# Rounding and clipping of quantised weights moved from the quantise stage into the latent attention stage

## The diff under test

The latent stage now also loads the raw weights again, in eight groups, into buffers of the finished search. In each of the last eight rounds VectorE rounds one group, and ScalarE clips the group of the round before it in two activations (the last group after the rounds). The search gets two slots after each half round. The scales of the last group are chosen in a slot of the rounds. The quantise stage keeps the scaling (one VectorE operation from the stored levels), the turns and the halves. The search's buffers stay allocated through it.

```diff
@@ -229,6 +229,17 @@
         self.differed = st.sem("ss_differed")
         self.squared = st.sem("ss_squared")
         self.summed = st.sem("ss_summed")
+        self.raw_loaded = [st.sem(f"ss_raw_loaded{k}") for k in range(2)]
+        self.rounded = st.sem("ss_rounded")
+        self.lifted = st.sem("ss_lifted")
+        self.levelled = st.sem("ss_levelled")
+        flat = lambda tile: tile[:].rearrange("p a n -> p (a n)")
+        self.raw = (flat(self.wt), flat(self.unit))
+        self.loose = flat(self.below)[:, 0:4 * GL].bitcast(I8).rearrange("p (k n) -> p k n", k=2)
+        self.lift = flat(self.halves).bitcast(BF16)
+        self.levels = flat(self.error)[:, 0:4 * GL].bitcast(I8).rearrange("p (g n) -> p g n", n=2 * GL)
+        self.inverse = self.base
+        self.LEVELS = GROUPS // 2
 
     def use(self, *banks):
 
@@ -393,8 +404,37 @@
             self.build_unit(dve, g + 1)
         if at == 7 and g + 1 < self.GROUPS:
             self.take_low(dve, g + 1)
-        if at == 12 and 1 <= g < self.GROUPS:
+        if at == 12 and 1 <= g <= self.GROUPS:
             self.choose(dve, g - 1)
+
+    def load_raw(self, sp, g):
+
+        if g == 0:
+            sp.wait_ge(self.summed, self.STEPS)
+        wait(sp, self.rounded, g - 1)
+        sp.dma_start(self.raw[g % 2], self.weights[:, g * 2 * self.GL:(g + 1) * 2 * self.GL]
+                     ).then_inc(self.raw_loaded[g % 2], 16)
+
+    def round_raw(self, dve, g):
+
+        nc, at = self.nc, slice(g * 2 * self.GB, (g + 1) * 2 * self.GB)
+        if g == 0:
+            self.chain.done(nc.vector.reciprocal(self.inverse[:], self.scales[:]))
+        dve.wait_ge(self.raw_loaded[g % 2], 16 * (g // 2 + 1))
+        wait(dve, self.lifted, g - 1)
+        nc.vector.tensor_tensor(self.blocks(self.loose[:, g % 2, :]), self.blocks(self.raw[g % 2]),
+                                self.inverse[:, at].unsqueeze(2).broadcast_to([P, 2 * self.GB, BLOCK]),
+                                ALU.mult).then_inc(self.rounded, 1)
+
+    def clip_levels(self, act, g):
+
+        nc = self.nc
+        act.wait_ge(self.rounded, g + 1)
+        wait(act, self.levelled, g)
+        nc.scalar.activation(self.lift, self.loose[:, g % 2, :], ACT.Relu, bias=QMAX).then_inc(self.lifted, 1)
+        act.wait_ge(self.lifted, g + 1)
+        nc.scalar.activation(self.levels[:, g, :], self.lift, ACT.Relu, scale=-1.0,
+                             bias=2.0 * QMAX).then_inc(self.levelled, 1)
 
     def choose(self, dve, g):
 
@@ -1322,10 +1362,10 @@
         out_mm = st.sem("lat_out_mm")
         x_ready = st.sem("lat_x_ready")
         SCORES, SHARED, PV, TURNED = 0, 2, 3, 4
-        FIRST_SLOTS, ROUND_SLOTS = 4, (1, 2)
+        FIRST_SLOTS, ROUND_SLOTS = 4, (2, 2)
         GROUP = 4
...
@@ -1334,6 +1374,7 @@
                         if 0 <= s + ahead < H:
                             run(s + ahead)
                     fill(slots)
+                late(s - (H + 3 - search.LEVELS))
 
         with nc.Block() as block:
 
@@ -1343,6 +1384,8 @@
                 sp.dma_start(tables[:], w["rope"]).then_inc(loaded, 16)
                 sp.dma_start(w_kr[:], w["W_kr"]).then_inc(loaded, 16)
                 search.rest(search.sp_slot, sp)
+                for g in range(search.LEVELS):
+                    search.load_raw(sp, g)
 
             @block.gpsimd
@@ -1458,17 +1501,22 @@
                     nc.scalar.activation(probs_t[:, h % 2, 0:2, :].rearrange("p m n -> p (m n)"), psum[:, TURNED, :],
                                          ACT.Copy).then_inc(copied_a, 1)
 
+                def clip(g):
+                    if g >= 1:
+                        search.clip_levels(act, g - 1)
+
                 def copy_lat(h):
                     wait(act, out_mm, upto(h // GROUP - 2, OT))
                     act.wait_ge(pv_mm, upto(h))
                     nc.scalar.activation(lat_t[:, h % (2 * GROUP), :], psum[:, PV, 0:OWN],
                                          ACT.Copy).then_inc(lat_copied, 1)
 
-                rounds(lambda k: search.slots(search.act_slot, act, k),
+                rounds(lambda k: search.slots(search.act_slot, act, k), clip,
                        ((lambda h: copy_projection(h, 0), 3), (lambda h: copy_projection(h, 1), 2),
                         (copy, 0)),
                        ((exponentials, 1), (copy_lat, -1)))
                 search.rest(search.act_slot, act)
+                search.clip_levels(act, search.LEVELS - 1)
 
             @block.vector
             def _(dve):
@@ -1506,6 +1554,10 @@
                     nc.vector.tensor_copy(probs_t[:, h % 2, 2:4, :].rearrange("p m n -> p (m n)"),
                                           psum[:, TURNED + 1, :]).then_inc(copied_v, 1)
 
+                def round_raw(g):
+                    if g >= 0:
+                        search.round_raw(dve, g)
+
                 def take(h):
                     thresholds.take(dve, 1)
 
@@ -1519,11 +1571,10 @@
                         nc.vector.scalar_tensor_tensor(x_res[:, t, :], psum[:, SHARED, :], gates[:, 1:2], x_res[:, t, :],
                                                        ALU.mult, ALU.add).then_inc(x_ready, 1)
 
-                rounds(lambda k: search.slots(search.dve_slot, dve, k),
+                rounds(lambda k: search.slots(search.dve_slot, dve, k), round_raw,
                        ((maxima, 1), (copy, 0), (take, 0)), ((normalise, 1), (add_out, -2), (take, 0)))
                 search.rest(search.dve_slot, dve)
                 dve.wait_ge(x_ready, H // GROUP * OT)
-                search.choose(dve, search.GROUPS - 1)
 
...
@@ -1602,7 +1653,7 @@
     return last
 
 
...
@@ -1612,18 +1663,11 @@
     QUADS = GL // 512
     RING = 3
     BANKS_USED = 4
-    POOL_SCALED = (2, 4, 6)
     with Stage(nc) as st:
-        wt = st.sbuf("qw_w", [P, GROUPS, GL])
-        level = st.sbuf("qw_level", [P, RING, GL], I8)
-        clipped = st.sbuf("qw_clipped", [P, RING, GL], BF16)
-        rscale = st.sbuf("qw_rscale", [P, GROUPS * GB])
-        loaded = [st.sem(f"qw_loaded{g}") for g in range(GROUPS)]
+        wt = st.sbuf("qw_w", [P, RING, GL])
+        negative = st.sbuf("qw_negative", [P, GROUPS * GB])
         own = st.sem("qw_own")
-        rounded = st.sem("qw_rounded")
-        clipped_ready = st.sem("qw_clipped_ready")
-        scaled_v = st.sem("qw_scaled_v")
...
@@ -1649,23 +1686,6 @@
 
         with nc.Block() as block:
 
-            @block.sync
-            def _(sp):
-                sp.dma_start(wt[:, 0, :], weight[:, 0:GL]).then_inc(loaded[0], 16)
-                for g in range(1, GROUPS):
-                    sp.dma_start(wt[:, g, :], weight[:, g * GL:(g + 1) * GL]).then_inc(loaded[g], 16)
-
-            @block.gpsimd
-            def _(pool):
-                for g in range(GROUPS):
-                    pool.wait_ge(rounded, g + 1)
-                    wait(pool, scaled_v, by_dve(g - RING) if g >= RING else 0)
-                    nc.gpsimd.tensor_scalar(clipped[:, g % RING, :], level[:, g % RING, :], QMAX, -QMAX,
-                                            ALU.min, ALU.max).then_inc(clipped_ready, 1)
-                    if g in POOL_SCALED:
-                        pool.wait_ge(clipped_ready, g + 1)
-                        scale(nc.gpsimd, g, scaled_p)
-
             @block.scalar
             def _(act):
                 for n in range(GROUPS * QUADS):
@@ -1675,15 +1695,13 @@
             @block.vector
             def _(dve):
                 chain = Chain(dve, own)
-                chain.done(nc.vector.reciprocal(rscale[:], scales))
-
-                def round_levels(g):
-                    if g >= GROUPS:
-                        return
-                    dve.wait_ge(loaded[g], 16)
-                    wait(dve, clipped_ready, g - RING + 1)
...
-                    nc.vector.tensor_tensor(blocks(level[:, g % RING, :]), blocks(wt[:, g, :]), wide(rscale[:, some(g)]),
-                                            ALU.mult).then_inc(rounded, 1)
+                chain.done(nc.vector.tensor_scalar(negative[:], search.scales[:], -1.0, None, ALU.mult))
+
+                def scale(g):
+                    wait(dve, turned, (g - RING + 1) * QUADS)
+                    nc.vector.scalar_tensor_tensor(blocks(wt[:, g % RING, :]), blocks(search.levels[:, g, :]), QMAX,
+                                                   wide(negative[:, some(g)]), ALU.subtract,
+                                                   ALU.mult).then_inc(scaled, 1)
 
                 def take_low(g):
...
@@ -1692,13 +1710,10 @@
                         nc.vector.tensor_tensor(place(1, g, q), bank_of(n), place(0, g, q),
                                                 ALU.subtract).then_inc(low_copied, 1)
 
-                round_levels(0)
-                round_levels(1)
+                scale(0)
                 for g in range(GROUPS):
-                    if g not in POOL_SCALED:
-                        dve.wait_ge(clipped_ready, g + 1)
```

(36 more changed lines are left out.)

## The program it belongs to

```python
SHRINKS = np.linspace(0.4, 1.0, 16); QMAX = 15
def mse_quant_dequant(w):                       # blocks of 64 along the input dimension
    wb = w.reshape(O, I // 64, 64)
    base = jnp.maximum(jnp.max(jnp.abs(wb), -1, keepdims=True), 1e-08) / QMAX
    for s in SHRINKS:
        scale = base * s
        deq = jnp.clip(jnp.round(wb / scale), -QMAX, QMAX) * scale
        err = jnp.sum((deq - wb) ** 2, axis=-1, keepdims=True)
        ...                                     # keep the scale of the smallest error
    return (jnp.clip(jnp.round(wb / best_scale), -QMAX, QMAX) * best_scale).reshape(O, I)
h = jnp.maximum(x @ quantised(w_fc).T, 0.0)     # w_fc: 2048 x 512
return (h * h) @ quantised(w_proj).T            # w_proj: 512 x 2048
...
# latent attention, 16 heads: q_r, k_r, then
scores = jnp.einsum('bhsr,bhlr->bhsl', q_r, k_r)
attn = jax.nn.softmax(scores, axis=-1)
ctx_c = jnp.einsum('bhsl,bld->bhsd', attn, kv_rope)
```

## Where the time went without the edit

| | before |
|---|---|
| median of 3 runs | 1376.63 us (1372.39 to 1380.13) |
| profiled execution, its own time | 1370.15 us |
| its span, slowest core | 1368.4 us (other cores from 1344.3) |
| PE busy | 939.8 us, 69% |
| DVE busy | 936.0 us, 68% |
| ACT busy | 639.1 us, 47% |
| POOL busy | 436.8 us, 32% |

### Its profile

The page is one execution under the profiler, slowest core; times in us unless marked ns, Lnnn a source line. Parts: engine busy times, 40 slices in busy tenths (PEclk is TensorE's granted clock), DMA queues, the critical chain, the costliest instruction groups (busy, mean ns, idle before and its releaser), DMA issues. The chain is left out here.

```text
span 1368.4 us, 15695 instructions; the slowest of 8 cores (1344.3 to 1368.4 us)
## 1 busy us (share of the span) xinstructions
PE 939.8 (69%) x5224; PEld 471.4 (34%) x5224; DVE 936.0 (68%) x1500; ACT 639.1 (47%) x1225; POOL 436.8 (32%) x376
## 2 busy tenths in 40 slices
PE   1558787975456577766998677889344868567557
PEld 0223334342222122223632234445234633245224
DVE  4556665367686699999487668677597877449630
ACT  2347753463564366656287445433023338524122
POOL 3502221120543255437262422100072049425100
PEclk9757996898667799887599789999856979878769
DMA  5600100001542011117610100000330024233100
GB/s 136 141 0 0 30 2 16 16 1 31 178 154 61 31 32 31 32 31 254 215 39 17 39 16 1 0 1 0 101 145 1 1 77 144 68 124 101 41 10 16
DMA packets 25537, 79.91 MB, mean 58 GB/s; under 512 B 4177, under 2 KB 5842, under 8 KB 20978
## 3 DMA queue, kind: packets, MB, share of 16 engines
q1 hardware_dynamic: 20338, 70.52, 16.2%
q10 hardware_dynamic: 5120, 8.39, 2.7%
HBM read 69.98 MB, written 0.52 MB: 52 GB/s over the span
## 5 line engine op out<-in xcount | busy, mean ns | idle before, releaser
L282 POOL TENSOR_SCALAR ss_below<-ss_unit 128x1024 uint8<-128x1024 f32 x256 | 288.9, 1129 | 542.8 <-PE psum L308 471.9
L305 PE MATMUL psum<-ss_stack,ss_minus 128*64 128x512 f16 x1024 | 245.9, 442 | 140.2 <-ACT ss_error L352 106.0
L388 DVE TENSOR_REDUCE ss_errors<-ss_error 128x16 f32<-128x1024 f32 x256 | 299.1, 1211 | 52.8 <-ACT ss_error L352 47.9
L352 ACT ACTIVATE ss_error<-psum 128x512 f32<-128x512 f32 x512 | 273.9, 608 | 74.8 <-PE psum L308 46.3
L308 PE MATMUL psum<-ss_below,ss_add 128*64 128x512 fp8e4 x1024 | 243.1, 435 | 0.0
L305 PEld LDWEIGHTS psum<-ss_stack,ss_minus 128*64 128x64 f16 x1024 | 72.4, 120 | 300.1 <-issue 231.7
L308 PEld LDWEIGHTS psum<-ss_below,ss_add 128*64 128x64 bf16 x1024 | 75.9, 123 | 35.0 <-issue 22.3
L600 PE MATMUL psum<-gat_probs_t,gat_feat 128*64 128x512 f32 (+1 forms) x128 | 51.1, 549 | 13.4 <-ACT gat_sum_t L684 13.4
L1663 POOL TENSOR_SCALAR qw_clipped<-qw_level 128x2048 bf16<-128x2048 int8 x8 | 21.0, 2628 | 116.4 <-DVE qw_level L1685 116.3
L1716 PE MATMUL psum<-ident,qw_w 128*128 128x128 f32 x128 | 26.0, 386 | 46.1 <-DVE qw_w L1638 19.4
L767 DVE COPY gat_probs_t<-psum 128x512 f32<-128x512 f32 (+1 forms) x32 | 17.8, 556 | 55.5 <-PE psum L588 55.5
(11 more groups left out here) (410 smaller groups left out, 1927.9 us busy)
## 6 DMA issues: line engine op xcount, KB each, us to landing
ss_w<-in_w_quantised SPq DMA_DIRECT2D x16, 512.0 KB, 4.3
ss_stack<-ss_halves ACTq DMA_DIRECT2D x64, 128.0 KB, 2.4
bf_whole<-in_d_w SPq DMA_DIRECT2D x8, 1024.0 KB, 7.3
qw_w<-in_w_quantised SPq DMA_DIRECT2D x8, 1024.0 KB, 15.2
lw_wq<-in_Wq SPq DMA_DIRECT2D x4, 1024.0 KB, 6.9
out_weights<-in_Wo SPq DMA_DIRECT2D x4, 1024.0 KB, 6.6
s_whole<-in_W0g SPq DMA_DIRECT2D x4, 1024.0 KB, 5.7
s_whole<-in_W1g SPq DMA_DIRECT2D x16, 256.0 KB, 2.6
```

The lines of the kernel that those rows point to most:

```text
L282: self.nc.gpsimd.tensor_scalar(self.below[:, n % self.RING, :], self.unit[:, g % self.UNITS, :], -1.0 / (FIRST + s), QMAX, ALU.mult, ALU.a ...
L305: nc.tensor.matmul(acc[half(row), :], self.minus[:], self.stack[:, g % self.UNITS, row, at], start=True, stop=False)
L352: self.nc.scalar.activation(self.error[:, n % self.ERRORS, k * 512:(k + 1) * 512], self.psum[:, self.bank_of[2 * n + k], :], ACT.Square, b ...
L388: nc.vector.tensor_reduce(self.errors[:, g % 2, :, s], self.blocks(self.error[:, n % self.ERRORS, :]), AX.X, ALU.add).then_inc(self.summed, 1)
```

## Forecast, written ahead of the run

It took VectorE and TensorE to bound late latent rounds without search slots, and VectorE the quantise stage. -30 + 18 = -12 us against 1376.63 gave near 1365, stated as 1366 us, range 1355 to 1379.

## On the chip

Faster: a run takes 1.0% less time than it did.

The changed kernel takes 1364.02 us (median of 4 runs, 1361.07 to 1365.42), 12.7 us less than the 1376.7 us of the kernel before on the same chip. The ratio is 0.9897, with a 95% interval from 0.9857 to 0.9937.

A forecast was written before the change was run, and what follows sets the result against it.

The forecast's parts named there:

- -30 and +18 us: Quantise stage: 30 us removed; late latent stage and its end: 18 us given back; sum -12 us.
- faster by over 0.5%: Whole kernel: outcome given 0.60, against 0.27 for within 0.5% and 0.13 for slower.
- the three parts of the 18 us: Late latent stage: 8 us for roundings, 2 us for ScalarE's clips, 8 us after the last residual addition.
- The quantise stage loses 30 us.: Quantise stage: DMA wait and one of two wide passes per group go; some 69 us becomes about 39.5.
- The roundings cost 11 us in the first four late rounds, of which 3 are absorbed.: Last latent rounds: roundings of 2.3 us and a 1.75 us reciprocal on full VectorE; 8 us stay.
- The clips hold the round back by another 2 us.: Late latent rounds: ScalarE's clips between exponentials and copies may add 2 us, least certain term, could be 3.
- Behind the last residual addition 8 us more.: Latent stage's end: two roundings and two pairs of clips, about 10 us, replace a 2 us choice.
- The denser slots are the same work for TensorE.: Latent stage's search: denser slots give TensorE the same work, so nothing is counted for them.
- The strongest way to the other side: Late rounds: clips ahead of exponentials and copies, TensorE waiting for squares; 3 us in each of seven rounds, about 1386 us.

## Review

### Why the prediction was right

The prediction was 1366 us with a range from 1355 to 1379, from a sum of -30 and +18 us; measured were 1364.02 us and, between the two traces, -30.5 and +18.5 us. It gave "faster by over 0.5%" a chance of 0.60, and the kernel is 1.0% faster. The range also holds the 1376.7 us of no change, so it is the two terms and not the range that test the reasoning. That the total came within 2 us is in part luck: the three parts of the 18 us missed by +1.9, -0.6 and -0.8 us, which nearly cancel, and the interval of the timed gain alone reaches from 9 to 20 us.

The main cause of the measured outcome is the shorter quantise stage. VectorE sets its length, and it fell from 69.4 to 38.9 us, because eight wide roundings, a reciprocal, the wait of 5.7 us for the first loads and the waiting for GpSimd (12.8 us over its 13 wide operations) left it, while three scalings that GpSimd had done came to it. It loses 30.5 us while the late latent stage grows by 18.5, so about 12 us are left, and 12.7 us were timed. The forecast step by step:

- "The quantise stage loses 30 us." Right. VectorE's rows were costed at their undisturbed 2.29 us, not at their mean of 3.34 us: eight scalings, 32 subtractions of 0.61 us and one small operation gave 39.5 us, and 38.9 were measured. What was hidden in the old means showed when rounding, clipping and loading were put back into the quantise stage with GpSimd left out: the stage took 64.4 us, though VectorE did three scalings more than before. In the trace before, seven of VectorE's 13 roundings and scalings on each core were lengthened, to as much as 5.70 us, and 55 of these 56 end 2.13 to 2.16 us after the GpSimd operation that was under way when they were issued. The Trainium skill, in "SBUF — State Buffer", section "SBUF: two separate sides", says that an operation of VectorE with two inputs in SBUF and one of GpSimd that reads SBUF hold a shared pair of ports by turns, the later one blocked until the first ends. By that rule, the trace agrees: two roundings of 3.97 and 5.70 us are the remainder of GpSimd's operation and 2.1 us more, while the subtractions, which read one input from PSUM, keep their pitch beside it.
- "The roundings cost 11 us in the first four late rounds, of which 3 are absorbed." The mechanism was right, the absorbed part too large. A round like those has no idle time of VectorE between its maxima at 938.83 and 944.40 us before the change, and the round there grew from 5.57 to 7.76 us. With the clips left out, the rounds up to the last head's first residual addition were longer than before by 3.99 + 1.09 + 4.77 = 9.9 us, against 8 forecast; of the first four only about 1 us was absorbed, where VectorE waits for head 11's output product. The fifth and the sixth rounding, 4.5 us that the forecast did not name, did vanish: VectorE had waited 4.98 us for the last head's product, and waits 0.53 us with the clips left out. With the roundings left out instead, the first late round was back at 6.51 us (6.44 before).
- "The clips hold the round back by another 2 us." Without them it is 1.4 us less, all of it near the last head, whose output copy on ScalarE stands behind clips (the step to its first residual addition was 1.41 us shorter). The clip was guessed at 2 us or at most 2.4, and measures 1.91 us. The Trainium skill, in "ScalarE: Activation LUTs", section "What ACT_TABLE_LOAD costs", gives 186 ns + 0.833 ns per element for an activation with immediate scale and bias; from this an estimate for 2048 elements is 1.89 us, and the trace agrees with 1.91.
- "Behind the last residual addition 8 us more." Measured 7.2 us: from the last addition to the next stage 11.60 us instead of 4.37. With the clips left out, 5.6 us of them go. It is a rounding and two pairs of clips in a row, each waiting for the one before, where a choice of scales of 2 us stood.
- "The denser slots are the same work for TensorE." Right: the stretch with them took 158.7 us before and 159.0 us after, and 159.8 us with the old density in the changed kernel, differences smaller than those between the cores of one trace.
- The strongest way to the other side was that clips ahead of exponentials, and TensorE waiting in the denser slots, would cost 3 us in each of seven rounds, 1386 us in all. Neither occurred. In the timeline after, ScalarE is idle for 1.8 us or more before the exponentials of the late rounds, waiting for VectorE's maxima, and with the clips left out the late rounds stay as long (10.43 and 12.04 us against 10.42 and 12.10).

The gain splits into two parts. With loading, rounding and clipping placed back into the quantise stage and GpSimd still left out, the kernel took 1368.55 us, a ratio of 0.9946 to the kernel before: about 7.4 us come from GpSimd's absence and from the last choice of scales moving out of the tail (4.95 and 2.34 us in the traces). The other 4.5 us come from the place. That move takes 25.6 us out of the quantise stage (64.4 to 38.9) and puts 20.9 us into the end of the latent stage (the 18.5 and the 2.34): 11.3 us up to the last head's additions, mostly because VectorE was full there as well, and 9.6 us behind them, where a rounding and two pairs of clips run with nothing beside them to hide under. So the move recovers less than a fifth of what it takes out.

### What to carry to other kernels

Cost the operations that stay at their undisturbed duration, taken from a row where the sharing engine is idle, and not at their group's mean; the difference here was 2.29 against 3.34 us. Before work is moved under another stage, read the receiving engine's idle time round by round: in a round where VectorE has next to none, a 2.29 us operation costs nearly 2.29 us (2.19 here), and where it waits 5 us for a product, two of them cost nothing. What a pipeline of two engines still has to do after the last head has nothing to hide under, here a rounding and four clips in a row, so it is the first place to look at; no run here shortened it without leaving work out.

### What the runs showed of the hardware that was not expected

The wait between VectorE and GpSimd goes both ways. GpSimd's clip takes 1.89 us alone and 3.87 us when it starts while VectorE's scaling (991.92 to 994.20) runs: it ends 1.75 us after that. VectorE's subtractions from PSUM, four in 2.47 us, kept that pace beside a GpSimd operation of 5.54 us. A VectorE operation that reads int8 from SBUF with a broadcast scale and writes f32 took as long as one that reads f32 and writes int8 (2289 and 2284 ns for 2048 columns), so the narrower input brought nothing that shows.
